# A Mamba block's prologue: which PSUM buffers hold the transposed rows and softplus, and where the turning of rows stands

## What was changed

The turned rows go to the buffers 0 and 2 of `da`, softplus always uses buffer 1, and `wp` moves to `yp`. `write_whole` is called once, at the head of PE's program, on the identity. `turn` and `turned` 1 to 3 and `norm(2)` take other places, T1 stands ahead of Z0, and Z1 is evacuated behind the first two items' factors. A wait on `du_ready` is added ahead of the factors of the first item in buffer 1.

```diff
-        tp = da[:, 0:2].rearrange("p k s n -> p (k s) n")
-        wp = da[:, 2]
+        tp = da[:, 0::2]
+        wp = yp[:].rearrange("p (c n) -> p c n", c=2)
...
-        BEFORE = (CONV0, CONV1, DELTA0, DELTA1, BC, BT, T0, Z0, T1, Z1)
+        BEFORE = (CONV0, CONV1, DELTA0, DELTA1, BC, BT, T0, T1, Z0, Z1)
...
-        SOFT, SOFT_FIRST, BEFORE_SOFT, AFTER_SOFT = 1, 2, 4, 11
+        SOFT, BEFORE_SOFT, AFTER_SOFT = 1, 4, 11
...
-        def soft(m):
-
-            return da[:, SOFT_FIRST if is_at(m, 0) else SOFT]
+        soft = da[:, SOFT]
...
             def write_whole(banks):
 
-                for h in range(H2):
-                    last = nc.tensor.matmul(banks[:, h, :], ident[:], uz[:, 1, 2, :], start=True, stop=True)
+                for h in range(2):
+                    last = nc.tensor.matmul(banks[:, h, :], ident[:], ident[:].unsqueeze(1).broadcast_to([P, CH, P]),
+                                            start=True, stop=True)
                 return last
...
                     for c in range(CH):
-                        last = nc.tensor.transpose(tp[:, n % 4, c * P:(c + 1) * P], xh[:, n % 4, c, :], ident[:])
+                        last = nc.tensor.transpose(tp[:, n % 4 // 2, n % 2, c * P:(c + 1) * P], xh[:, n % 4, c, :], ident[:])
                     last.then_inc(tp_ready, 1)
 
             pe.wait_ge(id_ready, 1)
+            write_whole(soft).then_inc(bank_set, 1)
             turn(0)
...
             project(DELTA1, 0, 0, before(DELTA1))
-            write_whole(soft(0)).then_inc(bank_set, 1)
             project(BC, 0, 0, before(BC))
+            turn(1)
             pe.wait_ge(skip_ready, H2 + 2)
             softplus(0)
             project(BT, 0, 0, before(BT))
+            turn(2)
             project(T0, 0, 0, before(T0))
-            turn(1)
+            project(T1, 0, 0, before(T1))
+            turn(3)
             project(Z0, 0, 0, before(Z0))
-            project(T1, 0, 0, before(T1))
-            turn(2)
             project(Z1, 0, 0, before(Z1))
-            turn(3)
             pe.wait_ge(tp_free, PAIRS)
-            write_whole(da[:, SOFT]).then_inc(bank_set, 1)
             for no, stage in enumerate((CONV0, CONV1)):
                 project(stage, 1, 1, len(BEFORE) + no)
...
                     elif not first:
                         free(act, n - 1, j + ITEMS)
+                    elif BUFFER[i] == SOFT:
+                        act.wait_ge(du_ready, 1)
...
             log(0)
+            turned(1)
             softplus(0)
             evacuate(BT, 0, 0, before(BT))
+            turned(2)
             evacuate(T0, 0, 0, before(T0))
-            turned(1)
+            evacuate(T1, 0, 0, before(T1))
+            turned(3)
             evacuate(Z0, 0, 0, before(Z0))
-            evacuate(T1, 0, 0, before(T1))
-            turned(2)
-            evacuate(Z1, 0, 0, before(Z1))
-            turned(3)
             act.wait_ge(tp_free, PAIRS)
             act.wait_ge(decay_ready, 2)
-            act.wait_ge(bank_set, 2)
...
                 factors(0, 1)
                 if first:
+                    evacuate(Z1, 0, 0, before(Z1))
                     evacuate(CONV0, 1, 1, len(BEFORE))
...
             norm(1)
             lost(0)
+            norm(2)
             inputs(0, 0)
-            norm(2)
             norm(3)
```

More of the change, by code:

```diff
@@ L360, in softplus @@
                 for h in range(H2):
-                    nc.tensor.matmul(soft(m)[:, h, :], neg_ident[:], absx[:, h, :], start=False, stop=False,
+                    nc.tensor.matmul(soft[:, h, :], neg_ident[:], absx[:, h, :], start=False, stop=False,
                                      skip_group_check=True)
-                    last = nc.tensor.matmul(soft(m)[:, h, :], ident[:], relux[:, h, :], start=False, stop=True,
+                    last = nc.tensor.matmul(soft[:, h, :], ident[:], relux[:, h, :], start=False, stop=True,
                                             skip_group_check=True)
@@ L538, in one_more @@
                 act.wait_ge(sp_exp, m + 1)
-                nc.scalar.activation(soft(m), absx, ACT.Identity, bias=1.0).then_inc(sp_one, 1)
+                nc.scalar.activation(soft, absx, ACT.Identity, bias=1.0).then_inc(sp_one, 1)
             def log(m):
                 act.wait_ge(sp_lost, m + 1)
-                nc.scalar.activation(soft(m), soft(m), ACT.Ln).then_inc(sp_log, 1)
+                nc.scalar.activation(soft, soft, ACT.Ln).then_inc(sp_log, 1)
             def softplus(m):
                 act.wait_ge(sp_sum, m + 1)
-                nc.scalar.activation(delta, soft(m), ACT.Copy).then_inc(delta_copied, 1)
+                nc.scalar.activation(delta, soft, ACT.Copy).then_inc(delta_copied, 1)
                 act.wait_ge(delta_copied, m + 1)
@@ L566, in turned @@
                     act.wait_ge(tp_ready, n + 1)
-                    nc.scalar.activation(xhT[:, 2 * n:2 * n + 2, 1:S + 1], tp[:, n % 4, :].rearrange("p (b t) -> p b t", b=2),
+                    nc.scalar.activation(xhT[:, 2 * n:2 * n + 2, 1:S + 1], tp[:, n % 4 // 2, n % 2, :].rearrange("p (b t) -> p b t", b=2),
                                          ACT.Copy).then_inc(tp_free, 1)
@@ L754, in lost @@
                 dve.wait_ge(sp_one, m + 1)
-                nc.vector.scalar_tensor_tensor(absx, soft(m), -1.0, absx, ALU.add, ALU.subtract).then_inc(sp_lost, 1)
+                nc.vector.scalar_tensor_tensor(absx, soft, -1.0, absx, ALU.add, ALU.subtract).then_inc(sp_lost, 1)
             def inputs(m, par):
                 dve.wait_ge(delta_ready, m + 1)
-                nc.vector.tensor_tensor(dd[:, 1], soft(m), uz[:, 1 - par, 2:4, :], ALU.mult).then_inc(du_ready, 1)
+                nc.vector.tensor_tensor(dd[:, 1], soft, uz[:, 1 - par, 2:4, :], ALU.mult).then_inc(du_ready, 1)
             def gate(n, par, h):
```

## What the kernel has to compute

```
u, x_gate = split(LN(x) @ in_proj_w)                      # 256 inner channels each
u         = silu(conv3(u) + conv_b)                        # three taps along time
delta,b,c = split(u @ x_proj_w)                            # b and c: 16 states each
delta     = softplus(delta @ dt_proj_w + dt_proj_b)
h_t       = exp(delta_t * a) * h_(t-1) + delta_t * b_t * u_t   # 256 channels x 16 states
y_t       = sum_s h_t * c_t + u_t * D
out       = (y * silu(x_gate)) @ out_proj_w
```

## The kernel as it stood

| | |
|---|---|
| median of 3 runs | 1336.34 us (1336.02 to 1336.62) |
| profiled execution, its own time | 1338.06 us |
| span of the profiled execution | 1336.30 us |
| mean granted clock of TensorE | 0.957 |
| busy over the span | PE 84%, DVE 80%, ACT 71%, POOL 67% |

### Profiler output for the unedited kernel

One profiled execution on the slowest core, in us unless ns is written; L12 is line 12 of the kernel. 1 busy time (PEld: TensorE's weight loads), 2 busy tenths in 40 slices (PEclk: granted clock), 3 DMA queues, 4 the chain that ended last, 5 costly groups with the idle time before them and its releaser, 6 DMA issues. The chain is left out here.

```text
span 1336.3 us, 17096 instructions
## 1 busy us (share of the span) xinstructions
PE 1118.7 (84%) x4904; PEld 572.2 (43%) x4904; DVE 1070.8 (80%) x1399; ACT 944.6 (71%) x1699; POOL 893.8 (67%) x492
## 2 busy tenths in 40 slices
PE   3688988898898898898898886456998899999896
PEld 2333332342333333333333232144755346666696
DVE  7579999999999999999999999685483952222288
ACT  3678788788779779879878875255433966666786
POOL 0178999999999999999999999431011776000066
PEclk9989999999999999999999998667998999999998
DMA  5726545634725735644654563200000001111013
GB/s 167 153 66 132 120 105 127 137 86 126 165 63 123 173 74 117 158 96 113 140 117 107 126 143 95 76 0 0 1 0 25 0 0 36 38 44 36 12 33 95
DMA packets 48492, 114.51 MB, mean 86 GB/s; under 512 B 5824, under 2 KB 20928, under 8 KB 42304
## 3 DMA queue, kind: packets, MB, share of 16 engines
q1 hardware_dynamic: 46864, 112.62, 35.5%
q10 hardware_dynamic: 1584, 1.36, 0.3%
HBM read 75.16 MB, written 5.24 MB: 60 GB/s over the span
## 5 line engine op out<-in xcount | busy, mean ns | idle before, releaser
L680 POOL TENSOR_TENSOR states<-b_dup,dup 128x1024 f32<-128x1024 f32 x192 | 450.2, 2371 | 57.6 <-DMA dup<-dd 55.7
L689 POOL TENSOR_TENSOR states<-states,X 128x1024 f32<-128x1024 f32 x128 | 302.3, 2374 | 49.4 <-DVE states L741 49.4
L353 PE MATMUL yp<-states,fold 128*64 128x512 f32 x1024 | 254.1, 618 | 11.6 <-DVE states L750 7.8
L495 ACT ACTIVATE da<-dup,decay 128x512 f32<-128x512 f32 x384 | 245.8, 708 | 21.4 <-DVE states L750 11.4
L741 DVE TENSOR_TENSOR_SCAN states<-da,states 128x1024 f32<-128x1024 f32 x96 | 215.6, 2274 | 10.4 <-ACT da L495 10.3
L741 DVE TENSOR_TENSOR_SCAN da<-da,states 128x1024 f32<-128x1024 f32 x96 | 219.2, 2285 | 0.9
L750 DVE TENSOR_TENSOR states<-da,X 128x1024 f32<-128x1024 f32 x128 | 152.2, 1210 | 1.7
L1660 DVE TENSOR_TENSOR hx<-glx,upx 128x512 f32<-128x512 f32 x64 | 41.3, 684 | 126.6 <-ACT glx L1625 118.2
L353 PEld LDWEIGHTS yp<-states,fold 128*64 128x64 f32 x1024 | 63.7, 138 | 167.6 <-issue 151.4
L1849 POOL TENSOR_SCALAR put<-row_t,slot_i,slot_w 128x256 f32<-128x256 f32 x25 | 31.1, 1248 | 146.5 <-PE yss L1731 146.5
L299 PE MATMUL mp<-xhT,w_conv 128*128 (+1 forms) x192 | 91.2, 611 | 35.1 <-ACT prod L524 22.6
(11 more groups left out here) (199 smaller groups left out, 2087.7 us busy)
## 6 DMA issues: line engine op xcount, KB each, us to landing
dup<-dd SPq DMA_DIRECT2D x128, 256.0 KB, 8.1
X<-bc_rows SPq DMA_DIRECT2D x64, 512.0 KB, 8.5
b_dup<-bc_rows SPq DMA_DIRECT2D x32, 768.0 KB, 7.7
out<-X SPq DMA_DIRECT2D x3, 1024.0 KB, 5.1
wg<-in_wgT SPq DMA_DIRECT2D x16, 128.0 KB, 2.1
wu<-in_wuT SPq DMA_DIRECT2D x16, 128.0 KB, 2.1
wd<-in_wdT SPq DMA_DIRECT2D x16, 128.0 KB, 2.1
bc_rows<-bcf SPq DMA_DIRECT2D x16, 64.0 KB, 1.6
```

Of the source, the lines that this page charges most:

```text
L353: last = nc.tensor.matmul(yp[64 * i:64 * i + 64, :], fold[:], states[:, (2 * step + i) % RING, s, :], start=False, stop=(q == 3 and s == S ...
L495: ins = nc.scalar.activation(factors[:, s, :], dup[:, par, 0, h, g, :], ACT.Exp, scale=decay[:, col:col + 1])
L680: nc.gpsimd.tensor_tensor(states[:, i % RING], b_dup[:, par, s0:s0 + SPI, :], dup[:, par, 1, h, g, :].unsqueeze(1).broadcast_to([P, SPI, N ...
L689: nc.gpsimd.tensor_tensor(states[:, i % RING], states[:, i % RING], c_dup[:, par, s0:s0 + SPI, :], ALU.mult).then_inc(hc_pool, 1)
```

## A guess before measuring

DVE bounds the loop, a chain of waits the prologue: first factors 12.7 us earlier, 9.5 left behind CONV0, less 2.0 for PE's clock, gives 7.5 us gained from 1336.34: 1328.8, range 1325.3 to 1333.0.

## Timing with the edit

The kernel needs nearly the same time, 0.41% less.

The changed kernel takes 1329.55 us (median of 20 runs, 1325.99 to 1341.79) where the kernel before takes 1336.34 us in the same comparison (20 runs, 1331.53 to 1341.76). The ratio is 0.9959, with a 95% interval from 0.9941 to 0.9978: 2.9 to 7.9 us faster. Executions more than 1.5% above the fastest of their kernel count as slow, and the ratios leave them out, while the medians here are over all. The profiled execution took 1328.90 us for a span of 1327.1, at a mean granted clock of 0.954.

The account below looks back on a forecast made before the run.

Parts of the forecast that it names:

- Parts 1 and 2: Prologue to `inputs`: new buffers, early `write_whole`, and `turn(1)`, `norm(2)`, `turned(1)` inside softplus cost nothing; `inputs` stays at 47.50.
- Part 3: From `inputs` at 47.5 to ACT's first factors: these come at 58.5 in place of 71.17, 12.7 us earlier.
- Part 4: CONV0 of pair 1 is late next, behind Z1's reading: read at 64.5 against 74.02, so 9.5 us are left.
- The clock term: PE's clock in CONV0 of pair 1: loss between 0 and 2.9 us, taken as +2.0, leaving 7.5 us gained.
- the sum that the prediction worked out by it, 7.2: Gain by the skill page's rule alone, throttled by default until activity releases it: 9.5 - 2.3 = 7.2 us.
- The later wait: Wait of 1.75 us at 101.81, behind slow PE work: could go or stay; gone under a full clock, 1325.1.
- rival A: PE's clock stays full: gain 9.5 us, time 1326.8, or 1325.1 with the later wait gone; chance 0.15.
- The signs: Wrong if `inputs` later than 48, POOL's first product later than 58, or DVE busy under 52.2 of 53 us in the loop.
- Rival C: In the loop POOL's lead holds DVE back in 15 later pairs; at 0.7 us a pair, 1339.3; chance 0.05.
- D: Softplus held up by `norm(2)` or `turn(1)`, delaying transfers and POOL's start; time about 1329.5; chance 0.08.

Follow-up runs that it names:

- before_again: The kernel before, profiled once more without edit; 1339.49 us (1 run).
- after_again: The changed kernel, profiled and run once more without edit; median 1329.92 us (12 runs), interval 0.9913 to 0.9982.
- fill_first: Changed kernel with PE's fill for item 2 ahead of the convolutions of pair 1; median 1328.33 us (8 runs).
- warm_z1_back: Changed kernel with Z1 evacuated ahead of the first factors and idle products in PE's gaps, except two ahead of CONV0; median 1327.13 us (10 runs).
- order_only: Changed kernel's new order with the old buffers, so `write_whole` again behind the last turned rows; median 1333.95 us, ratio 0.9995.
- z1_back: Changed kernel with Z1 evacuated ahead of the first factors again, without idle products; median 1331.59 us (12 runs).
- buffers_only: New buffers, single early `write_whole` and `wp` in `yp`, every engine's order as in the kernel before; median 1339.93 us, ratio 1.0040.
- pool_waits: As `buffers_only`, with POOL also waiting for the last normalised rows before its first product; median 1332.40 us (10 runs).
- act_early: Changed kernel with fill for item 2 ahead of the convolutions, fill for item 3 between them, factors of items 2 to 4 earlier; 1328.76 us (9 runs).
- act_earlier: As `act_early`, with the factors of item 5 also made ahead of DELTA1's reading; median 1323.93 us, ratio 0.9883.

## Looking back

### Why the prediction came out as it did

The forecast was 1328.8 in a range from 1325.3 to 1333.0, and 1329.55 was measured. The mechanism held: the wait for `write_whole` went, and CONV0 of pair 1 came next. Three terms did not hold. Against the span of the profile, 2.0 us too much were taken off for the clock, 1.75 were left out for item 9, and 1.84 were missing for the late `inputs`. Two of them nearly cancelled and the third is the 1.7 us between 1328.8 and the 1327.1 measured. That the median lies within 1 us of the forecast is therefore luck in part. By its parts:

- **Parts 1 and 2** held from softplus on: nothing was lost by the early `write_whole` or by `turn(1)`, `norm(2)` and `turned(1)` inside softplus. From DELTA1's start to `inputs` it is 12.94 us in `before` (34.56 to 47.50) and 12.95 in `after` (36.39 to 49.34). But `inputs` did not start at 47.5 but at 49.34 and 48.08. The step that failed is that everything up to 47.50 would repeat. Of the 1.84 us, 0.59 stood already in DELTA0's start (31.48 against 30.89), and 1.25 came behind it with DELTA0's lower clock. The kernel before shows both in its second profile (`before_again`: 0.78 and 1.05). One profile had been read, and which of its stages could lose their clock had not been asked.
- **Part 3** held: first factors at 11.0 us from `inputs` by its working, 11.26 measured twice. POOL's start was nearer to binding than forecast. In `after_again` POOL starts 10.73 us from `inputs` in place of 9.69, and in that profile and in `fill_first` the first scan waited for POOL, not for ACT. It cost nothing: item 3 is at +25.35 in both profiles of the changed kernel.
- **Part 4** held: CONV0 read 9.5 us earlier at the full clock by its working; from `inputs` it is 26.52 before and 17.39 after, 9.13. Why this is the point, and not the first factors, `warm_z1_back` shows.
- **The clock term** failed: +2.0 was taken and 0 measured, in both profiles. The lower bound was right and so was the size of the upper one (5.49 and 5.46 against 2.84: +2.65, in `order_only` and `z1_back`). The step that failed is the place of the fall: the prediction put it in CONV0, behind Z0 and Z1. In the changed kernel it came behind the idle stretch ahead of T1 and cost `turn(3)` and Z0 1.5 us together, and PE was back at 1.00 when CONV0 began. PE's wait right ahead of CONV0 does not tell its level either: it was 1.89 us with the full clock (`after`), 3.27 with the lower (`order_only`), and 0.78 with the lower (`z1_back`). What decides it stays open. The page "TensorE: Matmul & The Clock Gate" of the Trainium skill, section "The HAM clock gate", says that activity releases the throttle. The stages with idle products in front of them, all at the full clock, agree, but the sum that the prediction worked out by it, 7.2, took 2.3 us off for a CONV0 that lost nothing.
- **The later wait** of 1.75 us (item 9) was named as a possible gain in rival A and left out of the forecast. It went, in both profiles: 9.13 us at item 3 and 1.75 there make 10.9, and the last scan comes 11.0 us earlier (800.1 to 789.1). It goes with the clock of pair 1's softplus, as the line under the table says.
- **The signs.** Two of the three signs of being wrong that the prediction names appeared: `inputs` later than 48 and POOL's first product later than 58 (59.03). They did not mean what they were to mean, that softplus is held up, since the delay stood ahead of it. The scan of item 2 came at 71.29, as forecast, but by two errors: `inputs` 1.84 us late and CONV0 at the full clock.

So in the profiles the price of rival A came true, which gave 1325.1 with the later wait gone; its condition, that the clock stays full, held from CONV0 on. The late `inputs` of that execution brings its span to 1327.1. By spans the change gains 9.2 us, or 10.5 over two profiles each; by medians it gains 6.8 and 7.2 (1337.17 to 1329.92 in the second comparison), by the interval 2.9 to 7.9. What lies between is open. Executions in which CONV0 or the softplus of pair 1 lose their clock would give it, at 2.65 and 1.5 to 3.1 us each, but the two profiles of the changed kernel show none of them.

The gain's parts, at item 3 from `inputs`, one on top of the other: 4.45 us by the buffers (`buffers_only`), 3.0 by `norm(3)` away from POOL (`pool_waits`, which gets there in another way), and 1.7 that are left for the rest of the order, 9.1 in all. The other way round, the order alone gives 3.35 with CONV0 at the lower clock, or 6.0 without that, and the buffers the rest. So either part gains by itself in its profile, and how the 9.1 are shared depends on the clock level met. Rival C did not happen (DVE 52.35 us of 53, as before), nor D.

### What to carry to other kernels

A removed wait is worth what the next chain leaves of it: ask which stage starts latest once it is gone, and move that one, not the first instruction of the bound engine. Here 12.4 us at the first factors became 9.1 at item 3, and of the 5.0 us that `act_early` won there 1.0 was left at item 5, until `act_earlier` moved that as well. An elementwise step of DVE that runs beside POOL's products can cost twice its time (8.22 against 4.20 us here), so short preparation belongs ahead of POOL's start. Where runs scatter by 10 us, compare distances between landmarks of the profile, and price a stage at both of PE's clock levels.

### What the runs showed of the hardware

- `norm(3)`, 16 DVE instructions, takes 8.22 to 8.29 us beside POOL's products and 4.18 to 4.20 without them.
- DELTA0's clock level is not a property of the program: 1.98 and 3.36 us in two executions of the kernel before. In `pool_waits` DELTA1 and the first products of softplus fell too (DELTA1 3.37 us), and `inputs` came at 51.91.
- PE waited 0.78 us ahead of CONV0 both with the full clock (`warm_z1_back`, 2.81 us) and with the lower (`z1_back`, 5.46 us); with the lower, the granted clock had been at 0.50 for some 8 us before it.
- The time from the last scan to the end, in code that no kernel here changes, is 484.8 to 500.0 us in 14 profiles, six of them within 488.0 to 488.7. It goes with TensorE's granted clock in the 200 us behind the last scan: 0.86 in `buffers_only` and `act_early` (484.8 us), 0.82 in `before` and `after` (488.7 us), 0.76 in `order_only` (500.0 us). How much of the scatter of the unprofiled runs this makes was not measured.
